# Second half of a two-layer perceiver kernel: a new place for the context keys, the context values, the gates and six expert banks, and attention by pairs of tiles

## The chip, the cores and the metric

The kernel runs on one core of a Trainium2 chip. The metric is device time in microseconds (us): the median of repeated runs, 1844.35 us before the change.

## What is computed

32 sequences of 64 tokens with 256 features (2048 rows) pass two layers; each layer adds a cross attention, an attention and a feed-forward, each on a layer-normalised input. The first cross attention (over 1601 context rows) is the kernel's first half and is not touched. The rest, the second half, is, for each group of 512 rows:

```python
x = x + attn0(ln(x))            # within a sequence, one head, width 256
x = x + W2(gelu(W1 ln(x)) * mask_of_best_4_of_16_blocks)
# L1 cross attention, 16 heads of 16, causal, over the first 64 context rows
k, v = split(context @ Wkv.T); x = x + (softmax(mask(q k.T / 4)) v) @ Wout.T
x = x + attn1(ln(x))            # one shared head, width 128
w, sel = top_k(ln(x) @ Wr, 2)   # 8 experts, two kept
for e in range(8): x = x + gate[e] * (ln(x) @ We[e] + be[e])
```

## The kernel before

The rows stand as 4 groups g of 512 (GT = 4 tiles of 128 rows). `part_two` walks them two at a time: step i handles groups 2i and 2i+1 (r = 0 and 1), and there are two steps. In a step each engine runs, in program order and for r = 0 then r = 1, five parts: attention 0, feed-forward, cross attention, attention 1, experts. Nothing plans the order: each engine has its hand-written instruction list, and semaphores tie the lists together. There are 8 PSUM banks, assigned by constants (line 784 on).

**Normalising.** Only VectorE normalises. `normalise_other(part, r)`, first in each part of its list, makes the rows that TensorE needs next (the other r of the same part, or r = 0 of the next one), after that group's previous part has been added to x. TensorE turns them (`turn_next`, line 1329), and ScalarE copies the turned columns. GpSimd adds a bias row to x once such rows are ready (`add_row`, line 1039).

**Cross attention.** TensorE makes the keys (line 1443, banks 5 and 6), then, when the previous part is added to x (`banks_free(2, r)`), the values (line 1447, banks 7, 2, 3, 4), then the queries (line 1454). ScalarE copies keys (L1110), values (L1117, two instructions for each bank) and queries (L1122). SyncE spreads the keys over a zeroed tile `wide_k` with 16 DMAs (L1010), 8 for each key chunk c, and then loads the context of the next group (L1003) once the values exist. Then come 8 score steps n (tile n // 2, chunk n % 2): scores (L1465), mask and maximum on VectorE (L1248, L1251), subtraction on GpSimd (L1044), exp on ScalarE (L1129), and, two and three steps later, transposes (L1474), their copy (L1126) and the value products (L1487). Step 0 needs chunk 0 of `wide_k`, step 1 chunk 1. VectorE divides (L1237, L1240), TensorE turns the result (L1493) and multiplies it by the output weight (L1500).

**Attention.** Projections (L1357), values (L1362), scores (L1372); mask, maximum, scale on VectorE (L1189, L1191, L1192); four exps (L1086), one for each tile, then one signal; four transposes into bank 1 (L1378), one copy of them (L1089), four products (L1384) in banks 2 and 3, added to x (L1201).

**Experts.** Router (L1513), then for each tile t four pairs of experts into banks 3 to 6 (L1521). From t = 1 on a bank waits until VectorE has added both experts of the pair before it there (L1291). After t = 0 TensorE waits for the gates, turns them into bank 7 (L1527), waits for ScalarE's copy (L1140) and makes the gated expert bias in banks 0 and 1 (L1531), which VectorE adds (L1298). VectorE normalises (L85 to L100) before it makes the gates (L1272 to L1283).

**Feed-forward.** Router into bank 0, eight hidden chunks (L1405) through banks 3 and 4 with a Gelu each (L1097), the block mask spread through banks 5 and 6 (L1416), and the output products (L1411).

Of the kernel before, what the change touches and what calls it, by code (L numbers as in the profile page):

```python
# [12 lines left out]
P = 128  # L13
# [17 lines left out]
GT = 4  # L31
# [764 lines left out]
ROUTER_BANK = 0  # L796

# [21 lines left out]
def part_two(nc, a, out_dram, x_res, ident, own):  # L819
# [5 lines left out]
    with ExitStack() as ctx:  # L825
# [234 lines left out]
        def _(act):  # L1060
# [6 lines left out]
            def step(i, is_last):  # L1067
# [5 lines left out]
                def attention(s, r):  # L1073
                    n = 4 * i + 2 * s + r
                    lins = 4 - 2 * s
                    if r == 0:
                        wait_in(act, f"att{s}_in")
                    before = 12 * i + (8 + 2 * r if s else 4 * r)
                    for c in range(lins):
                        act.wait_ge(lin_ready, before + c + 1)  # L1080
                        act.activation(lin[:, c, :], bank[LIN_BANKS[c]][:, :], ACT.Identity, bias=att_b[s][:, c:c + 1]).then_inc(lin_copied, 1)
                    act.wait_ge(vals_ready, 2 * n + 1)
                    act.activation(vals[:, 0:2, :].rearrange("p t d -> p (t d)"), bank[6][:, :], ACT.Copy).then_inc(vals_copied, 1)
                    act.wait_ge(att_steps, ATT_STEPS * n + 3)
                    for t in range(GT):
                        last = act.activation(att_p[:, t, :], masked[:, t, :], ACT.Exp, bias=att_shift[:, t:t + 1], scale=SCALE[s], accum_out=att_sum[:, t:t + 1])  # L1086
                    last.then_inc(att_exp, 1)
                    act.wait_ge(att_turned, n + 1)
                    act.activation(att_pt[:, :], bank[1][:, :], ACT.Copy).then_inc(att_turned_copied, 1)  # L1089
                    cols_of_next(3 * s, r)  # L1090

                def feed_forward(r):

                    g = 2 * i + r
                    for c in range(HC):
                        act.wait_ge(hidden_ready, HC * g + c + 1)
                        act.activation(hidden[:, c, :], bank[3 + c % 2][:, :], ACT.Gelu).then_inc(gelu_done, 1)  # L1097
                        if c == HC - 2:
                            act.wait_ge(keep_turned, g + 1)
                            act.activation(keep_t[:, :], bank[7][0:NB0, :], ACT.Copy).then_inc(keep_copied, 1)  # L1100
                    cols_of_next(1, r)

                def cross_attention(r):

                    g = 2 * i + r
                    if r == 0:
                        wait_in(act, "cross_in")
                    for c in range(2):
                        act.wait_ge(xk_ready, 2 * g + c + 1)
                        act.activation(xk[:, c, :, :].rearrange("p b s -> p (b s)"), bank[5 + c][:, :], ACT.Copy).then_inc(xk_copied, 1)  # L1110
                    if r == 0:
                        act.wait_ge(pair_v_const, 16)
                    for k in range(4):
# [6 lines left out]
                    for c in range(2):  # L1120
                        act.wait_ge(xq_ready, 2 * g + c + 1)
                        act.activation(xq[:, c, :], bank[c][:, :], ACT.Copy).then_inc(xq_copied, 1)  # L1122
# [37 lines left out]
        def _(dve):  # L1160
            square = "p (t i j) -> p t i j"
            def step(i, is_last):
# [18 lines left out]
                def attention(s, r):  # L1181
# [13 lines left out]
                    dve.wait_ge(att_exp, n + 1)  # L1195
# [67 lines left out]
                def mix_experts(r):  # L1263

                    g = 2 * i + r
                    normalise_other(4, r)
# [17 lines left out]
                    for t in range(GT):  # L1284
                        for e in range(NE):
# [5 lines left out]
                            dve.scalar_tensor_tensor(out=x_tile(g, t), in0=bank[3 + e // 2][:, D * (e % 2):D * (e % 2) + D], scalar=gate[:, t, e:e + 1],  # L1291
                                                     in1=x_tile(g, t), op0=ALU.mult, op1=ALU.add).then_inc(expert_added, 1)
                        if t == 0:
# [6 lines left out]
                            dve.wait_ge(gate_bias_added, g + 1)  # L1300
                    dve.wait_ge(expert_added, GT * NE * (g + 1))
# [18 lines left out]
        def _(pe):  # L1320
# [11 lines left out]
            def step(i, is_last):  # L1332
# [13 lines left out]
                def attention(s, r):  # L1346
# [41 lines left out]
                def feed_forward(r):  # L1388
# [10 lines left out]
                    banks_free(1, r)  # L1399

# [24 lines left out]
                    pe.wait_ge(keep_copied, g + 1)  # L1425
                    for c in range(2):
# [9 lines left out]
                def cross_attention(r):  # L1436

                    g = 2 * i + r
                    if r == 0:
                        wait_in(pe, "cross_in")  # L1440
                    pe.wait_ge(first_in, 16 * g + 16)
                    for c in range(2):
                        pe.matmul(bank[5 + c][:, :], x_wk[:, P * c:P * c + P], ctx_first[:, :, 0, :], start=True, stop=True).then_inc(xk_ready, 1)
                    banks_free(2, r)
                    for k in range(4):
                        for b2 in range(2):
                            last = pe.matmul(bank[XV_BANKS[k]][:, D * b2:D * b2 + D], ctx_first[:, 2 * k + b2, :, :].rearrange("p e s -> p (e s)"), x_wv[:, :],
                                             start=True, stop=True)
                        last.then_inc(xv_ready, 1)
                    take_cols(2, r)  # L1450
                    yt = y_t[r]
                    for c in range(2):
                        for k in range(2):
                            last = pe.matmul(bank[c][:, :], x_wq[:, k, P * c:P * c + P], yt[:, k, :], start=(k == 0), stop=(k == 1))
                        last.then_inc(xq_ready, 1)
                    for n in range(SM + 3):
# [19 lines left out]
                        if n >= 3:  # L1476
# [3 lines left out]
                            if m == 0:  # L1480
                                pe.wait_ge(pair_v_done, 4 * g + 4)
# [7 lines left out]
                            last.then_inc(xo_ready, 1)  # L1489
                    pe.wait_ge(xo_done, GT * g + GT)  # L1490
# [6 lines left out]
                    pe.wait_ge(xot_by_dve, g + 1)  # L1497
                    for t in range(GT):
# [5 lines left out]
                def mix_experts(r):  # L1504
# [11 lines left out]
                    for t in range(GT):  # L1516
                        for e2 in range(NE // 2):
                            if t > 0:
                                pe.wait_ge(expert_added, GT * NE * g + NE * (t - 1) + 2 * e2 + 2)
                            for k in range(2):  # L1520
                                last = pe.matmul(bank[3 + e2][:, :], yt[:, k, tile(t)], experts[:, k, 2 * e2:2 * e2 + 2, :].rearrange("p e d -> p (e d)"),  # L1521
                                                 start=(k == 0), stop=(k == 1))
                            last.then_inc(expert_ready, 1)
                        if t == 0:
                            pe.wait_ge(gate_steps, GATE_STEPS * g + GATE_STEPS)
                            for t1 in range(GT):
                                last = pe.transpose(bank[7][0:NE, tile(t1)], gate[:, t1, :], ident[:, :])  # L1527
                            last.then_inc(gate_turned, 1)
                            pe.wait_ge(gate_copied, g + 1)
                            for t1 in range(GT):  # L1530
                                last = pe.matmul(bank[t1 // 2][:, D * (t1 % 2):D * (t1 % 2) + D], gate_t[:, tile(t1)], expert_b[:, :], start=True, stop=True)  # L1531
                            last.then_inc(gate_bias_ready, 1)
                        if t == GT - 2:
# [162 lines left out]
```

## Time and profile before

| | us |
|---|---|
| median of 3 runs | 1844.35 |
| lowest, highest | 1842.70, 1846.18 |
| the profiled execution | 1843.79 |
| its span | 1842.0 |
| first half of the span | to about 1262 |
| step i = 0, i = 1 of the second half | about 1263 to 1555, 1555 to 1842 |

The profile lists busy time of the engines (PE is TensorE, PEld its weight loads, DVE VectorE, ACT ScalarE, POOL GpSimd, SPq the DMA issues of SyncE). A wait in brackets is the time in which the engine had nothing to do just before the instruction, and who ended it.

### The profile page before, as it was taken

The page shows a single profiled execution, that of the slowest core. Times are in us where ns is not written, and L with a number is a line of the kernel's source. Part 1 is how long each engine was busy: PE and PEld are TensorE (multiplying, and loading weights), DVE is VectorE, ACT ScalarE, POOL GpSimd, SP SyncE. Part 2 cuts the span into 40 slices and gives each one's busy share as a digit, 9 for nine tenths or more (in the row PEclk, how much of TensorE's full clock was granted, in tenths as well). Part 3 has the DMA queues.
Part 4 walks back from the last instruction along what each step waited for, and adds up shares of the span by engine and source line. Part 5 has one row for each costly group of instructions (what it writes and reads, how often), then busy time and mean ns, then how long its engine had stood idle before and what let it go on. Part 6 is the DMA issues. An engine that isn't in the chain of part 4 may idle for free. (4 is left out here: it accounts for less than half of the span.)

```text
span 1842.0 us, 25775 instructions
## 1 busy us (share of the span) xinstructions
PE 1706.0 (93%) x8386; PEld 750.7 (41%) x8386; DVE 1088.6 (59%) x1744; ACT 739.3 (40%) x1357; POOL 1120.0 (61%) x494
## 2 busy tenths in 40 slices
PE   8479999999999999999999999977998899998888
PEld 7322332332333333323323323325654644565544
DVE  4355675676576576576566666535445666545565
ACT  1235545454554555455455455432223301314310
POOL 0178999999999999999999999862002201001200
PEclk9679999999999999999999999988998999999999
DMA  7311111211111111121121110004001000001000
GB/s 245 116 35 54 51 34 38 64 34 34 56 43 37 50 50 37 37 62 37 34 65 37 34 57 29 23 0 160 1 12 24 1 12 12 1 1 20 11 1 23
DMA packets 56219, 76.87 MB, mean 42 GB/s; under 512 B 19818, under 2 KB 43506, under 8 KB 55108
## 3 DMA queue, kind: packets, MB, share of 16 engines
q1 hardware_dynamic: 56164, 76.15, 14.1%
q8 instruction: 33, 0.54, 0.1%
q14 instruction: 22, 0.18, 0.0%
HBM read 34.89 MB, written 2.10 MB: 20 GB/s over the span
## 5 line engine op out<-in xcount | busy, mean ns | idle before, releaser
L308 POOL TENSOR_TENSOR sums<-sums,probs 128x1024 f32<-128x1024 f32 (+1 forms) x352 | 872.3, 2478 | 33.7 <-ACT probs L367 6.9
L412 DVE TENSOR_REDUCE maxes<-m_bank 128x1 f32<-128x801 f32 (+1 forms) x512 | 482.3, 983 | 388.8 <-PE m_bank L509 388.0
L367 ACT ACTIVATE probs<-s_bank 128x512 f32<-128x512 f32 (+1 forms) x832 | 474.5, 599 | 448.5 <-PE s_bank L530 435.0
L541 PE MATMUL v_bank<-probs,kv 128*64 128x512 f32 (+1 forms) x1664 | 408.8, 609 | 0.0
L527 PE MATMUL s_bank<-q_both,k_both 128*128 128x512 f16 (+1 forms) x832 | 324.3, 390 | 16.7 <-ACT probs L367 13.4
L530 PE MATMUL s_bank<-q_shift,k_one 65*128 65x512 f16 (+1 forms) x832 | 318.2, 382 | 1.6 <-DMA q_shift<-shift_row 1.6
L527 PEld LDWEIGHTS s_bank<-q_both,k_both 128*128 128x128 f16 (+1 forms) x832 | 81.0, 97 | 351.6 <-ACT probs L367 209.1
L1044 POOL TENSOR_TENSOR xs<-xs,xmax 128x512 f32<-128x512 f32 x32 | 33.4, 1042 | 296.1 <-DVE xmax L1251 296.1
L541 PEld LDWEIGHTS v_bank<-probs,kv 128*64 128x64 f32 (+1 forms) x1664 | 100.0, 136 | 204.8 <-issue 154.4
L509 PE MATMUL m_bank<-k_one,q_max 64*128 64x512 f16 (+2 forms) x512 | 134.0, 343 | 22.0 <-DVE maxes L412 20.4
L509 PE MATMUL m_bank<-k_both,q_max 64*128 64x512 f16 (+2 forms) x512 | 134.1, 343 | 0.0
L421 DVE RECIPROCAL w_bank<-w_bank 128x512 f32<-128x512 f32 x32 | 107.4, 3356 | 28.3 <-PE w_bank L550 28.3
L1521 PE MATMUL bank<-experts,y_t 128*128 128x512 f32 x256 | 117.0, 614 | 0.0
L308 POOL TENSOR_TENSOR sums<-probs 128x1024 f32<-128x1024 f32 x32 | 75.1, 2347 | 45.4 <-ACT probs L367 45.4
L1039 POOL TENSOR_TENSOR x_res<-x_res,att_row 128x1024 f32<-128x1024 f32 x8 | 18.9, 2360 | 136.7 <-DVE y L100 136.7
L284 POOL TENSOR_TENSOR kv_next<-products 128x832 f32<-128x832 f32 x32 | 62.4, 1948 | 58.6 <-DVE products L397 58.6
L397 DVE TENSOR_TENSOR products<-raw,turns 128x1664 f32<-128x1664 f32 x32 | 88.1, 2753 | 2.3 <-POOL kv_next L284 2.1
L530 PEld LDWEIGHTS s_bank<-q_shift,k_one 65*128 65x128 f16 (+1 forms) x832 | 83.0, 100 | 15.3 <-DMA q_shift<-shift_row 2.1
L1291 DVE SCALAR_TENSOR_TENSOR x_res<-bank,gate,x_res 128x256 f32<-128x256 f32 x128 | 62.0, 484 | 43.9 <-PE bank L1521 40.3
L509 PEld LDWEIGHTS m_bank<-k_one,q_max 64*128 64x128 f16 x512 | 28.5, 94 | 131.8 <-issue 74.4
L289 POOL TENSOR_TENSOR k_split<-kv_next,k_split 128x832 f16<-128x832 f32 x32 | 56.7, 1771 | 34.7 <-ACT k_split L330 34.7
L1065 ACT ACTIVATE y_t<-bank 128x512 f32<-128x512 f32 x40 | 22.0, 597 | 134.3 <-PE bank L1329 134.3
(155 smaller groups left out, 1900.2 us busy)
## 6 DMA issues: line engine op xcount, KB each, us to landing
kv<-kv_next SPq DMA_DIRECT2D x32, 416.0 KB, 2.9
raw<-in_ctx SPq DMA_DIRECT2D x32, 384.0 KB
q_both<-q_hi SPq DMA_DIRECT2D x128, 64.0 KB, 2.1
wo<-in_wo SPq DMA_DIRECT2D x2, 2048.0 KB, 12.7
q_max<-q_hi SPq DMA_DIRECT2D x32, 128.0 KB, 2.4
k_one<-k_both SPq DMA_DIRECT2D x32, 128.0 KB, 2.2
q_shift<-q_lo SPq DMA_DIRECT2D x64, 64.0 KB, 2.0
k_one<-k_both SPq DMA_DIRECT2D x32, 72.1 KB, 1.9
```

The lines of the kernel that those rows point to most:

```text
L284: pool.tensor_tensor(kv_next[j][:, :, :].rearrange(halves, e=2), products[:, :, 0, :].rearrange(halves, e=2), products[:, :, 1, :].rearran ...
L308: pool.tensor_tensor(sums[j][0:rows(k), :, :], before[0:rows(k), :, :], probs[k % RING][0:rows(k), :, :], ALU.add).then_inc(sum_added, 1)
L367: act.activation(probs[k % RING][0:n_rows, half, :], s_bank[u % 2][0:n_rows, :], ACT.Exp).then_inc(exp_done, 1)
L397: dve.tensor_tensor(products[:, :, :, :], raw[j][:, :, :].unsqueeze(2).broadcast_to([P, KT, 2, DC]), turns[:, :, :, :], ALU.mult).then_inc ...
L412: dve.tensor_reduce(maxes[:, g, part:part + 1], m_bank[r][:, 0:end - first], AX.X, ALU.max).then_inc(max_taken, 1)
L421: dve.reciprocal(w_bank[:, :], w_bank[:, :]).then_inc(inverted, 1)
L509: last = pe.matmul(m_bank[r][:, col:col + w], q_max[j][of, 2 * pair:2 * pair + 2, :].rearrange("p h s -> p (h s)"), k_rows[of, keys], star ...
L527: pe.matmul(out, k_both[j][:, keys], q_both[j][:, heads, :].rearrange("p h s -> p (h s)"), start=True, stop=False)
L530: pe.matmul(out, k_one[j][0:DC + 1, keys], q_shift[j][0:DC + 1, heads, :].rearrange("p h s -> p (h s)"), start=False, stop=True).then_inc( ...
L541: last = pe.matmul(v_bank[DC * half:DC * half + DC, :], kv[j][0:rows(t), t, :], probs[t % RING][0:rows(t), half, :], start=(t == 0), stop= ...
L1291: dve.scalar_tensor_tensor(out=x_tile(g, t), in0=bank[3 + e // 2][:, D * (e % 2):D * (e % 2) + D], scalar=gate[:, t, e:e + 1], in1=x_tile( ...
L1521: last = pe.matmul(bank[3 + e2][:, :], yt[:, k, tile(t)], experts[:, k, 2 * e2:2 * e2 + 2, :].rearrange("p e d -> p (e d)"), start=(k == 0 ...
```

## The change

Keys of group 2i are made within the feed-forward of r = 1, and keys of group 2i+1 at the end of the score steps of group 2i. The values follow behind score steps 0 and 1, and ScalarE places them between its first exps. VectorE's `normalise_other(4, r)` moves from before the gates to behind the first tile's experts and the bias. The pairs of experts go round six banks. The attention's exp, transposes, copy and products are signalled two tiles at a time, and the transposes use banks 1 and 0.

```diff
+EXPERT_BANKS = (3, 4, 5, 6, 2, 7)
 # ScalarE, attention
-                    last.then_inc(att_exp, 1)
-                    act.wait_ge(att_turned, n + 1)
-                    act.activation(att_pt[:, :], bank[1][:, :], ACT.Copy).then_inc(att_turned_copied, 1)
+                        if t % 2:
+                            last.then_inc(att_exp, 1)
+                    for h in range(2):
+                        two = slice(2 * P * h, 2 * P * h + 2 * P)
+                        act.wait_ge(att_turned, 2 * n + h + 1)
+                        act.activation(att_pt[:, two], bank[1 - h][:, two], ACT.Copy).then_inc(att_turned_copied, 1)
+                def copy_keys(g, banks):
+                    for c in range(2):
+                        act.wait_ge(xk_ready, 2 * g + c + 1)
+                        act.activation(xk[:, c, :, :].rearrange("p b s -> p (b s)"), bank[banks[c]][:, :], ACT.Copy).then_inc(xk_copied, 1)
 # ScalarE, feed_forward, ahead of the Gelus
+                    if r == 1:
+                        copy_keys(2 * i, XS_BANKS)
 # ScalarE, cross_attention: queries copied, then place_values(0), then the steps
                     for n in range(SM + 2):
...
                             act.activation(xp[n % 2][:, :], xs[n % XR][:, :, :].rearrange("p h s -> p (h s)"), ACT.Exp, scale=float(HD) ** -0.5).then_inc(xp_done, 1)
+                        if n < 3:
+                            place_values(n + 1)
+                    if r == 0:
+                        copy_keys(g + 1, XOUT_BANKS)
 # VectorE, mix_experts
-                    normalise_other(4, r)
...
                             dve.wait_ge(gate_bias_added, g + 1)
+                            normalise_other(4, r)
 # TensorE, attention
-                    pe.wait_ge(att_exp, n + 1)
                     for t in range(GT):
-                        last = pe.transpose(bank[1][:, tile(t)], att_p[:, t, :], ident[:, :])
-                    last.then_inc(att_turned, 1)
-                    pe.wait_ge(att_turned_copied, n + 1)
+                        if t % 2 == 0:
+                            pe.wait_ge(att_exp, 2 * n + t // 2 + 1)
+                        last = pe.transpose(bank[1 - t // 2][:, tile(t)], att_p[:, t, :], ident[:, :])
+                        if t % 2:
+                            last.then_inc(att_turned, 1)
...
+                        if t % 2 == 0:
+                            pe.wait_ge(att_turned_copied, 2 * n + t // 2 + 1)
+                def keys_of_context(g, banks):
+                    pe.wait_ge(first_in, 16 * g + 16)
+                    if banks is XOUT_BANKS:
+                        pe.wait_ge(pair_v_done, 4 * g)
+                    for c in range(2):
+                        pe.matmul(bank[banks[c]][:, :], x_wk[:, P * c:P * c + P], ctx_first[:, :, 0, :], start=True, stop=True).then_inc(xk_ready, 1)
 # TensorE, feed_forward: ahead of the hidden chunks
+                    if r == 1:
+                        wait_in(pe, "cross_in")
+                        keys_of_context(2 * i, XS_BANKS)
 # ... and ahead of the first spread_blocks
+                    if r == 1:
+                        pe.wait_ge(xk_copied, 4 * i + 2)
 # TensorE, cross_attention: keys and values gone from its head; in the steps
-                            if m == 0:
-                                pe.wait_ge(pair_v_done, 4 * g + 4)
+                            if m in (0, 2, 6):
+                                pe.wait_ge(pair_v_done, 4 * g + (2, 3, 3, 4)[m // 2])
...
+                        if n == 1:
+                            values_of_context()
+                        if n == SM and r == 0:
+                            keys_of_context(g + 1, XOUT_BANKS)
...
+                    if r == 0:
+                        pe.wait_ge(xk_copied, 2 * g + 4)
 # TensorE, mix_experts
+                    def expert_pair(m):
+                        t, e2 = divmod(m, NE // 2)
+                        if m >= len(EXPERT_BANKS):
+                            pe.wait_ge(expert_added, GT * NE * g + 2 * (m - len(EXPERT_BANKS)) + 2)
...
+                    for m in range(GT * NE // 2):
+                        expert_pair(m)
+                        if m == NE // 2 - 1:
                             pe.wait_ge(gate_steps, GATE_STEPS * g + GATE_STEPS)
...
+                        if m == NE // 2:
                             pe.wait_ge(gate_copied, g + 1)
...
+                        if m == NE // 2 * (GT - 1) - 1:
                             pe.wait_ge(gate_bias_added, g + 1)
                             turn_next(4, r)
```

## Rows read from the trace of the kernel before

**Rows 1.** The page's first part: busy time, share of the span, instructions
```profile
PE 1706.0 (93%) x8386; PEld 750.7 (41%) x8386; DVE 1088.6 (59%) x1744; ACT 739.3 (40%) x1357; POOL 1120.0 (61%) x494
```
**Rows 2.** Stage by stage: stretch, length, busy PE, PEld, DVE, ACT, POOL, PEclk, DMA
```profile
1368.00:1407.30 39.30, 33.55 (x254) 19.26 (x253) 21.79 (x59) 17.44 (x32) 8.34 (x8) 0.96 0.13 21
1407.30:1447.20 39.90, 33.93 (x253) 19.77 (x253) 21.07 (x56) 16.16 (x31) 10.68 (x9) 0.91 0.12 21
1381.90:1385.50 3.60, 3.57 (x9) 0.90 (x9) 1.38 (x2) 0.00 (x0) 0.07 (x1) 0.53 0.17 58
1476.10:1514.60 38.50, 36.17 (x101) 18.05 (x100) 25.10 (x72) 1.90 (x4) 0.00 (x0) 0.91 0.00 1
1514.60:1555.40 40.80, 36.24 (x101) 17.99 (x100) 27.02 (x71) 1.90 (x4) 2.34 (x1) 0.92 0.04 13
1487.80:1495.00 7.20, 7.20 (x13) 4.15 (x14) 4.01 (x8) 0.00 (x0) 0.00 (x0) 0.53 0.00 0
1767.90:1804.80 36.90, 34.57 (x101) 16.95 (x101) 25.19 (x72) 1.90 (x4) 0.00 (x0) 0.95 0.00 1
1660.20:1699.70 39.50, 33.08 (x253) 20.38 (x252) 21.61 (x59) 17.66 (x32) 8.34 (x8) 0.96 0.12 21
1699.70:1740.10 40.40, 34.69 (x253) 20.99 (x253) 21.07 (x56) 16.26 (x31) 10.67 (x9) 0.92 0.10 14
```
**Rows 3.** Groups of instructions by line, second half: busy us, mean ns, idle before
```profile
L1465 PE MATMUL bank<-wide_k,xq 128*64 128x512 f32 x128 | 38.3, 693 | 15.3 <-DMA wide_k<-lin 15.3
...
L1378 PE MATMUL bank<-ident,att_p 128*128 128x128 f32 x32 | 5.3, 287 | 10.3 <-ACT att_p L1086 10.3
```
**Rows 4.** Timeline of a cross attention (i = 0, r = 0): start, us, instructions
```profile
1368.01 1.98 PE L1443 MATMUL bank<-ctx_first,x_wk 64*128 64x512 f32 x4
...
1369.85 10.39 SPq L1010 DMA_DIRECT2D wide_k<-lin  x16
...
1373.38 3.70 PE L1454 MATMUL bank<-y_t,x_wq 128*128 128x512 f32 x8
...
1374.10 1.38 DVE L100 TENSOR_SCALAR y<-x_res,mv,root 128x256 f32<-128x256 f32 x4
...
1381.93 3.62 PE L1465 MATMUL bank<-wide_k,xq 128*64 128x512 f32 x8 [3.85 <-DMA wide_k<-lin]
```
**Rows 5.** Timeline of an attention (i = 1, attention 0, r = 0)
```profile
1568.12 0.39 ACT L1086 ACTIVATE att_p<-masked,att_shift 128x128 f32<-128x128 f32 x1
...
1569.42 0.66 PE L1378 MATMUL bank<-ident,att_p 128*128 128x128 f32 x4 [0.86 <-ACT att_p L1086]
...
1570.77 1.99 PE L1384 MATMUL bank<-vals,att_pt 128*128 128x256 f32 x8 [0.69 <-ACT att_pt L1089]
```
**Rows 6.** Timeline of the experts, i = 0: VectorE at r = 0, GpSimd and VectorE at r = 1
```profile
1477.31 1.08 DVE L85 BATCH_NORM_STATS2 stats<-x_res 128x6 f32<-128x256 f32 x3
...
1483.03 0.19 DVE L1272 COPY logits<-bank 128x32 f32<-128x32 f32 x1
...
1486.28 0.19 DVE L1283 TENSOR_TENSOR gate<-gate,ginv 128x32 f32<-128x32 f32 x1
...
1522.05 2.34 POOL L1039 TENSOR_TENSOR x_res<-x_res,att_row 128x1024 f32<-128x1024 f32 x1 [65.47 <-DVE y L100]
1522.22 2.21 DVE L1274 TENSOR_TENSOR gate<-logits,top 128x32 f32<-128x32 f32 x1
```
**Rows 7.** Timeline of TensorE in the last experts (i = 1, r = 1)
```profile
1804.84 1.85 PE L1513 MATMUL bank<-router,y_t 128*128 128x8 f32 x16
...
1814.77 1.99 PE L1531 MATMUL bank<-expert_b,gate_t 8*128 8x256 f32 x8 [0.68 <-ACT gate_t L1140]
1816.69 20.87 PE L1521 MATMUL bank<-experts,y_t 128*128 128x512 f32 x48
```
**Rows 8.** Timeline of attention 1 (i = 0, r = 0), VectorE beside GpSimd
```profile
1453.97 0.69 DVE L1189 TENSOR_TENSOR masked<-bank,block_mask 128x512 f32<-128x512 f32 x1
1454.23 2.35 POOL L1039 TENSOR_TENSOR x_res<-x_res,att_row 128x1024 f32<-128x1024 f32 x1 [13.78 <-DVE y L100]
```

More of the change, by code:

```diff
@@ L1105, in cross_attention, with place_values @@
                     g = 2 * i + r
-                    if r == 0:
-                        wait_in(act, "cross_in")
                     for c in range(2):
[L1109 to L1113, printed above, removed]
+                        act.wait_ge(xq_ready, 2 * g + c + 1)
+                        act.activation(xq[:, c, :], bank[c][:, :], ACT.Copy).then_inc(xq_copied, 1)
+                    def place_values(k):
                         act.wait_ge(xv_ready, 4 * g + k + 1)
@@ L1119, in cross_attention @@
                         last.then_inc(pair_v_done, 1)
-                    for c in range(2):
-                        act.wait_ge(xq_ready, 2 * g + c + 1)
-                        act.activation(xq[:, c, :], bank[c][:, :], ACT.Copy).then_inc(xq_copied, 1)
+                    if r == 0:
+                        act.wait_ge(pair_v_const, 16)
+                    place_values(0)
                     for n in range(SM + 2):
@@ L1194, in attention @@
                     dve.tensor_copy(vals[:, 2:4, :].rearrange("p t d -> p (t d)"), bank[7][:, :]).then_inc(vals_by_dve, 1)
-                    dve.wait_ge(att_exp, n + 1)
+                    dve.wait_ge(att_exp, 2 * n + 2)
                     steps.then(dve.reciprocal(att_inv[:, :], att_sum[:, :]))
@@ L1290, in mix_experts @@
                                 dve.wait_ge(expert_added, GT * NE * g + m)
-                            dve.scalar_tensor_tensor(out=x_tile(g, t), in0=bank[3 + e // 2][:, D * (e % 2):D * (e % 2) + D], scalar=gate[:, t, e:e + 1],
+                            dve.scalar_tensor_tensor(out=x_tile(g, t), in0=bank[EXPERT_BANKS[m // 2 % len(EXPERT_BANKS)]][:, D * (e % 2):D * (e % 2) + D], scalar=gate[:, t, e:e + 1],
                                                      in1=x_tile(g, t), op0=ALU.mult, op1=ALU.add).then_inc(expert_added, 1)
@@ L1438, in cross_attention @@
                     g = 2 * i + r
[L1439 to L1449, printed above, removed]
                     take_cols(2, r)
@@ L1455, in cross_attention, with values_of_context @@
                         last.then_inc(xq_ready, 1)
+                    def values_of_context():
+                        banks_free(2, r)
+                        for k in range(4):
+                            for b2 in range(2):
+                                last = pe.matmul(bank[XV_BANKS[k]][:, D * b2:D * b2 + D], ctx_first[:, 2 * k + b2, :, :].rearrange("p e s -> p (e s)"), x_wv[:, :],
+                                                 start=True, stop=True)
+                            last.then_inc(xv_ready, 1)
                     for n in range(SM + 3):
@@ L1497, in cross_attention @@
                     pe.wait_ge(xot_by_dve, g + 1)
+                    if r == 0:
+                        pe.wait_ge(xk_copied, 2 * g + 4)
                     for t in range(GT):
@@ L1515, in mix_experts @@
                     banks_free(4, r)
[L1516 to L1524, printed above, removed]
+                    def expert_pair(m):
+                        t, e2 = divmod(m, NE // 2)
+                        if m >= len(EXPERT_BANKS):
+                            pe.wait_ge(expert_added, GT * NE * g + 2 * (m - len(EXPERT_BANKS)) + 2)
+                        for k in range(2):
+                            last = pe.matmul(bank[EXPERT_BANKS[m % len(EXPERT_BANKS)]][:, :], yt[:, k, tile(t)],
+                                             experts[:, k, 2 * e2:2 * e2 + 2, :].rearrange("p e d -> p (e d)"), start=(k == 0), stop=(k == 1))
+                        last.then_inc(expert_ready, 1)
@@ L1525, in mix_experts @@
+                    for m in range(GT * NE // 2):
+                        expert_pair(m)
+                        if m == NE // 2 - 1:
                             pe.wait_ge(gate_steps, GATE_STEPS * g + GATE_STEPS)
-                            for t1 in range(GT):
-                                last = pe.transpose(bank[7][0:NE, tile(t1)], gate[:, t1, :], ident[:, :])
+                            for t in range(GT):
+                                last = pe.transpose(bank[7][0:NE, tile(t)], gate[:, t, :], ident[:, :])
@@ L1528, in mix_experts @@
                             last.then_inc(gate_turned, 1)
+                        if m == NE // 2:
                             pe.wait_ge(gate_copied, g + 1)
-                            for t1 in range(GT):
-                                last = pe.matmul(bank[t1 // 2][:, D * (t1 % 2):D * (t1 % 2) + D], gate_t[:, tile(t1)], expert_b[:, :], start=True, stop=True)
+                            for t in range(GT):
+                                last = pe.matmul(bank[t // 2][:, D * (t % 2):D * (t % 2) + D], gate_t[:, tile(t)], expert_b[:, :], start=True, stop=True)
@@ L1532, in mix_experts @@
                             last.then_inc(gate_bias_ready, 1)
-                        if t == GT - 2:
+                        if m == NE // 2 * (GT - 1) - 1:
                             pe.wait_ge(gate_bias_added, g + 1)
```

## The prediction

> **What bounds the kernel now.** I read the page first, then the second half stage by stage, then the idle time of TensorE by line, then timelines of one stage of each kind. TensorE is busy for 93% of the span [rows 1], so time can go only where it stands idle, runs at its lower clock level, or does work that is not needed; the change drops no work. In the stages [rows 2] the reader is to see two things: each stage is longer than its busy PE, by 2.3 to 6.4 us, and the granted clock is below 1.00 in all of them. The idle time has names. The second score step waits for the keys to be spread, 15.3 us over four cross attentions [rows 3]; the attention's transposes wait 10.3 us for the exps [rows 3] and its products 0.69 us each for the copy [rows 5]; the experts wait for the gates. Behind a long wait the clock is at 0.53 to 0.50 of full, which is the level of 1.2 GHz: after 3.85 us of idleness eight score matmuls took 3.62 us [rows 4], in the stretch with 0.53 [rows 2]; after the wait for the gates it is 0.53 again for 7.2 us [rows 2].
>
> **Attention, eight times.** Removed: the wait of the first two transposes for the last two exps, and half of the copy. An exp lies 0.39 us behind the one before it [rows 5]. ScalarE is in order, so the first half copy still stands behind all four exps. The last exp ends at about 1569.4 (its transposes start at 1569.42), and the products at 1570.77 [rows 5]: 1.4 us. Now the first pair is turned in that time already, and half a copy of 128x256 stands between. No row has it; the exp of 128x128 is 0.39, and the gap that the whole copy makes for TensorE is 0.69 [rows 5]. I take 0.4, as it is fixed cost for the most part, so products start 0.45 us behind the exps: 0.95 us less. The second copy (0.4) hides behind the first two products (half of 1.99). 8 x 0.95 = **7.6 us**, between 4 (a half copy costs a whole one) and 9. Attention 1 stays bound by VectorE normalising the other group ahead of the mask; that chain starts at the products too, so it moves along with them.
>
> **Cross attention, four times.** They last 39.3, 39.9, 39.5 and 40.4 us, 159.1 together [rows 2].
> - *The stalls go from r = 0.* The 16 key DMAs take SyncE 10.39 us, and TensorE goes on 12.1 us after their start (1369.85 to 1381.93) [rows 4]. For r = 0 they now lie beside some 30 us of feed-forward. For r = 1 the copies stand behind the last transposed copy on ScalarE, about 7 us ahead of that group's first query matmul; 12.1 less 7 is 5.1, with the copies' own 0.6 a chunk some 5.8, against 4.6 at which step 1 could begin (queries 3.63, step 0 0.95). So 1.2 us of wait stay, twice. Removed 15.3, given back 2.4.
> - *The keys.* Four matmuls at the queries' pace (3.63 us for eight) are 1.8 us. They leave the head of all four stages (7.2), two go into the feed-forward in full (3.6), where TensorE has no idle time to hide them, and two stand ahead of the last transposes of r = 0, where some 0.8 us of waiting for the last exp cover them: 1.0 each, 2.0. ScalarE's two copies ahead of the Gelus (1.2) are covered by the two hidden chunks' matmuls; the banks 5 and 6 are free since the r = 0 mask. SyncE is idle there. The context load leaves some 14 us ahead of its first user: no cost.
> - *A new late one.* In r = 0 VectorE normalises the other group until 1375.48, 7.5 us into the stage [rows 4]. So far the scores came later; now they are there at 4.6, with the values filling TensorE until 10. Mask and maximum (1.4), subtraction (1.05), exp (0.65) end at 10.7, so the first transposes wait 0.7 and the first value products another 0.7, because two of the value placements stand ahead of that copy on ScalarE. 1.5 us, twice; in r = 1 normalising began earlier (0.7, twice): 4.4.
> - *The clock.* (1 - PEclk) x length is 1.6 + 3.6 + 1.6 + 3.2 = 10 us [rows 2]. Some 2 of it lie in idle time. Of the other 8 I take 6 back, since small waits remain.
>
> 159.1 - 15.3 + 2.4 - 7.2 + 3.6 + 2.0 + 4.4 - 6 = 143.0: **16.1 us**, between 9 (waits of r = 1 whole, clock not back) and 21 (all clock back, no late mask).
>
> **Experts, four times.** The last one shows what the stage is without a normalisation ahead of the gates: from the router (1804.84) to the end of its matmuls (1816.69 + 20.87) 32.7 us, with the gates ready in time and only 0.68 for the gate copy [rows 7]. That copy now has a pair of experts in front of it. The others have one turn more (0.87): 32.7 - 0.68 + 0.87 = 32.9. They last 38.5, 40.8 and 36.9 [rows 2], so 5.6 + 7.9 + 4.0, and 0.7 in the last: **18.2 us**. It includes the half clock behind the wait (0.53 over 7.2 us, 3.4 us [rows 2]). The cover: gates take 3.45 us (1483.03 to 1486.47) from the router on, TensorE's first four pairs 6.9, so they are in time. The moved normalisation takes 5.7 us (1477.31 to 1483.03) [rows 6]; it now starts about 14.3 us into the stage, behind the bias, and ends at 20.1; queued behind it on VectorE are all further adds, and pair 4's is done at 21.1. TensorE with six banks first wants that bank at 21.3, for pair 10. So nothing is lost, by a margin of 0.2 us; afterwards VectorE (1.0 a pair) gains on TensorE (1.74, from 20.87 for twelve [rows 7]). The turn behind pair 11 needs its rows at 24.8: in time. Bounds: 9 (half clock stays) to 18.5.
>
> A port is shared, too. In i = 0, r = 1 GpSimd's bias row follows the normalisation and has so far stretched a small VectorE tensor_tensor to 2.21 us beside its own 2.34 [rows 6], while a mask with one operand in PSUM took its usual 0.69 [rows 8]. Now expert adds lie there, one operand in PSUM; nearest is the mask, so 0; the far end is 2.0 us, once. The Trainium skill (SBUF — State Buffer, Who interferes with whom) says that a VectorE instruction with at most one SBUF input, outside the two-port modes, does not contend with GpSimd. Trace and rule agree; were the stretched row the one to go by, the sum would be 2.0 us higher.
>
> **The sum.** 7.6 + 16.1 + 18.2 = 41.9. Against the profiled execution, 1843.8 (span 1842.0), that is 1801.9; the median of the runs is 0.6 above it. I say **1801 us**.
>
> **Rivals.**
> - *The keys of r = 1 still stop step 1.* For it: the copies stand last in ScalarE's steps, and SyncE needs 10.39 us whatever happens [rows 4]. Against: they start some 8 us earlier than now. If the whole stall and its slow clock stay, 2 x (4.1 - 1.2 + 1.6) = 9: 1810. Chance 0.12.
> - *The lower clock stays.* For it: small waits remain in the cross attentions. Against: the last experts ran with one of 0.68 [rows 7]. 6 + about 10 in the experts: 1817. Chance 0.12.
> - *VectorE becomes the bound in the experts,* at pair 4's add behind the normalisation, where the margin is 0.2 us. If the 5.7 us are exposed in three stages, 17: 1818. Chance 0.06.
> - *Slower than before.* One mechanism: the clock drops in the cross attentions' score steps and stays low, since TensorE now enters them with a late mask and goes from bank to bank in short bursts. TensorE is busy there for 135 us [rows 2]; at 1.2 GHz for half of it, 67 us are lost: 1868. It decides from 42 / 135 = 31% on. Against: the same steps run at 0.96 and 0.91 now, with stalls three times as long. Chance 0.02. The Trainium skill (TensorE: Matmul & The Clock Gate, A second HAM failure mode: psum-queue depth-cycling) has this rule: with PSUM banks cycled through, TensorE idles so briefly and often that its clock oscillates. By it the experts' six banks would suffer too; the trace, with the last experts cycling four banks at a steady 1.74 us a pair [rows 7], does not bear it out.
> - *It does not do what it says:* gates first helps nothing since TensorE waits for a bank, keys early nothing since a later wait ends last; the time stays. The rows name the gates and the DMA as what ended the waits, so 0.01.
>
> **How the numbers follow.** The forecast has 0.67, with its bounds 1790 to 1812: the terms' good ends together give 4 to 7 us less than 1801, and one bad end of the clock or the keys 9 more. The first rival lies within. Left out are most of the second, the third and the slower one, 0.18 in all. Range 1790 to 1812. About 0.2% (3.7 us) is what a measurement of this kernel can tell from no change. All cases but the last two are faster: 0.97 faster, 0.01 same, 0.02 slower.
>
> **What would show it.** Right: no wait for the keys in r = 0 and about 1 us in r = 1, cross attentions of about 34 to 35 us and a feed-forward of r = 1 of 37; no wait of TensorE for gates, experts of 32.9 with PEclk 1.00; products of the attention about 0.45 us behind the last exp. Wrong: a wait at L1465 of 3 us or more in r = 1, PEclk under 0.95 in the new stages, TensorE waiting in the experts for an add at pair 10, or a half copy as long as the whole.

## The result

1796.19 us (1790.52 to 1798.72) against 1845.13 us for the kernel before: ratio 0.9732, 95% interval 0.9705 to 0.976. The profiled execution took 1798.72 us, its span 1796.3 us; it is the slowest of the four. The same kernel measured again gave 1794.23 us, ratio 0.9726 (0.9704 to 0.9748). So the gain is 48.9 and 50.2 us by the medians and 45.1 us by the two profiled executions, on which the accounts below rest.

Stage by stage, the profile after: stretch, length, busy PE, PEld, DVE, ACT, POOL, then PEclk. The rows answer to [rows 2].

```profile
1330.00:1368.90 38.90, 38.18 (x137) 22.50 (x137) 17.30 (x43) 7.52 (x13) 0.00 (x0) 0.96 0.10 14
1368.90:1402.90 34.00, 31.72 (x254) 18.85 (x253) 21.57 (x59) 17.13 (x32) 8.34 (x8) 1.00 0.09 17
1402.90:1436.30 33.40, 30.05 (x250) 18.10 (x249) 20.88 (x56) 14.97 (x29) 10.66 (x9) 1.00 0.09 17
1462.10:1494.80 32.70, 32.70 (x102) 16.43 (x101) 25.06 (x73) 1.90 (x4) 0.00 (x0) 1.00 0.00 1
1494.80:1527.50 32.70, 32.70 (x101) 16.36 (x100) 24.82 (x71) 1.90 (x4) 2.35 (x1) 1.00 0.05 16
1632.30:1666.30 34.00, 31.72 (x253) 18.85 (x252) 21.57 (x59) 17.13 (x32) 8.34 (x8) 1.00 0.08 16
1666.30:1700.40 34.10, 30.05 (x249) 18.12 (x248) 20.89 (x56) 14.97 (x29) 10.66 (x9) 1.00 0.06 9
1727.10:1759.80 32.70, 32.70 (x102) 16.42 (x101) 25.04 (x73) 1.90 (x4) 0.00 (x0) 1.00 0.00 1
```

The reader is to see lengths and the clock. The cross attentions fell from 39.3, 39.9, 39.5, 40.4 us to 34.0, 33.4, 34.0, 34.1, and the three expert stages from 38.5, 40.8, 36.9 to 32.7 each, in which TensorE is busy without a gap. All of these are at PEclk 1.00. (The last expert stage, not in the rows, went from 37.2 to 36.4 us.) The first row is a feed-forward of r = 1 with the keys in it: 38.9 us at 0.96, where it was 35.3 us at 1.00. The waits of TensorE in the second half are now these (engine, line, who ended it, us in total, times, longest):

```profile
PE bank L1393 <- ACT att_p L1087: 6.5, 11, 1.6
...
PE bank L1526 <- DVE vals L1254: 3.5, 4, 0.9
PE bank L1494 <- DMA wide_k<-lin: 3.0, 2, 1.8
PE bank L1439 <- DVE wo L1235: 2.9, 4, 0.7
PE bank L1503 <- ACT xp L1139: 2.9, 4, 0.8
PE bank L1516 <- ACT xpt L1136: 1.9, 4, 0.6
```

The 15.3 us for the keys [rows 3] are 3.0, both waits in r = 1; the 10.3 us for the exps [rows 3] are 6.5; the waits for gates, gate copy and attention copy are gone. L1516 is a new one: value products that wait for the copy of their transposes, which on ScalarE stands behind a placement of values.

### The profile page after: what moved, and what is told of

It reads as the page before. It is cut to its first block and busy times, and to the rows that moved or that the text cites. A ratio compares the mean times of both kernels' runs of the same rounds, so it can differ in the third digit from the quotient of the medians.

```text
span 1796.3 us, 25786 instructions
## 1 busy us (share of the span) xinstructions
PE 1691.9 (94%) x8386; PEld 743.6 (41%) x8386; DVE 1085.2 (60%) x1744; ACT 739.2 (41%) x1365; POOL 1120.1 (62%) x494
## 3 DMA queue, kind: packets, MB, share of 16 engines
q1 hardware_dynamic: 56164, 76.15, 14.3%
## 5 line engine op out<-in xcount | busy, mean ns | idle before, releaser
L1045 POOL TENSOR_TENSOR xs<-xs,xmax 128x512 f32<-128x512 f32 x32 | 33.4, 1042 | 275.8 <-DVE xmax L1265 275.8
L509 PE MATMUL m_bank<-k_one,q_max 64*128 64x512 f16 (+2 forms) x512 | 133.3, 341 | 21.7 <-DVE maxes L412 20.1
L1558 PE MATMUL bank<-experts,y_t 128*128 128x512 f32 x256 | 113.1, 595 | 0.0
L1040 POOL TENSOR_TENSOR x_res<-x_res,att_row 128x1024 f32<-128x1024 f32 x8 | 18.9, 2358 | 118.2 <-DVE y L100 118.2
```

Of the source, the lines that this page charges most:

```text
L509: last = pe.matmul(m_bank[r][:, col:col + w], q_max[j][of, 2 * pair:2 * pair + 2, :].rearrange("p h s -> p (h s)"), k_rows[of, keys], star ...
L1558: last = pe.matmul(bank[EXPERT_BANKS[m % len(EXPERT_BANKS)]][:, :], yt[:, k, tile(t)], experts[:, k, 2 * e2:2 * e2 + 2, :].rearrange("p e ...
```

## Where the time went, over all profiles

Each line adds up the lengths of the 8, 4, 4 and 4 stages of a kind in the second half, taken stage by stage as above. "slow" is the sum of length x (1 - PEclk): at most what the lower clock level costs, since part of it lies in idle time. The last column is the ratio of times to the kernel before, with its interval.

```
kernel          attn   ffn  cross  experts   all   slow   ratio
before         128.0 141.0  159.1   153.4   581.5  23.1   1
x_before       128.0 141.0  159.1   153.5   581.6  23.1   1.001  (0.9997, 1.0023)
after          120.3 146.5  135.5   134.5   536.8   7.1   0.9732 (0.9705, 0.976)
a_same (after) 119.2 146.5  134.4   134.6   534.7   4.4   0.9726 (0.9704, 0.9748)
x_att          120.2 141.0  161.1   156.9   579.2  27.7   0.9981 (0.9964, 0.9998)
x_experts      127.2 141.0  160.8   134.5   563.5  15.3   0.9903 (0.9873, 0.9933)
x_cross        128.5 148.2  135.4   152.5   564.6  16.4   0.9937 (0.9905, 0.9969)
x_keys_early   127.2 149.9  143.8   157.9   578.8  24.8   0.9981 (0.9953, 1.0008)
x_vals_late    126.8 141.0  189.2   155.2   612.2  46.8   1.0199 (1.0177, 1.022)
x_filled       128.5 141.0  167.3   154.7   591.5   9.2   1.0064 (1.0041, 1.0086)
a_four_banks   119.1 146.5  135.5   149.1   550.2  11.1   0.9844 (0.9822, 0.9865)
a_gates_late   120.2 148.2  135.7   148.0   552.1  14.8   0.9816 (0.978, 0.9853)
a_copy_first   119.7 148.2  134.1   134.5   536.5   9.0   0.974  (0.9716, 0.9764)
a_both         120.2 146.5  130.1   134.6   531.4   6.1   0.9727 (0.9707, 0.9748)
```

The whole change: attention -7.7, feed-forward +5.5, cross attention -23.6, experts -18.9, together 44.7 us; the remaining 1.0 us of the spans' 45.7 lies ahead of the second half. Of the 44.7, 16.0 are "slow".

## The experiments

**The parts alone.** x_att is the kernel before with the attention's edits alone, x_experts with those of the experts alone (`EXPERT_BANKS`, `expert_pair`, the moved `normalise_other(4, r)`), x_cross with those of keys and values alone.

> The kernel before with the attention by tile pairs alone. Theory (the sum of idle time and half clock that each part removes, parts independent): 0.95 to 1.0 us in each of eight attentions, 7.6 to 8 us less, the products starting 0.45 us behind the last exp. Rival (what is given back is mostly half-clock time, which the parts win only together): 3 us or less, with PEclk in the stages unchanged.

> The kernel before with the gates first and the six banks alone. Theory: all expert stages but the last at 32.7 us, 18 us less in all, and no wait of TensorE for the gates. Rival (a later wait takes their place, an add behind the moved normalisation, or the clock stays low): 10 us or less.

> The kernel before with the early keys and the late values alone. Theory: cross attentions of 34 us, the feed-forwards of r = 1 longer by 1.8 us or somewhat more, 16 to 20 us less; x_att, x_experts and x_cross together come to the whole change, 43 to 49 us. Rival: the three sum to clearly less than the whole, under 38 us, as they help one another.

Each part did its work in its own stages: attention -7.8 (x_att), experts -18.9 to 134.5 (x_experts), cross attention -23.7 and feed-forward +7.2 (x_cross). By the ratios x_att gained 3.5 us, where 7.6 to 8 were expected, x_experts 17.9 and x_cross 11.6 (16 to 20 expected), together 33.0 against 49.4 for the whole. How large the gap is depends on the measure: by the medians it is 3.7 + 19.6 + 15.7 = 39.1 against 48.9, by the one profile of each 2.3 + 18.0 + 16.9 = 37.2 against 44.7. The sum is clearly less than the whole by each; the stated bound of 38 is met by two of the three. In the profiles most of what is missing is in x_att: 5.5 us, in cross attentions and experts, which it does not touch; x_experts loses 0.9 so and x_cross nothing (16.9 against 16.5 in its own stages). The profile of x_cross is its fastest execution, 1823.22 us at a mean granted clock of 0.974; its other four took 1825.7 to 1836.01 us at 0.971 to 0.966. The timeline of TensorE in x_att, first cross attention, beside [rows 4]:

```profile
1373.54 1.08 PE L1484 MATMUL bank<-wide_k,xq 128*64 128x512 f32 x4
1378.46 3.68 PE L1484 MATMUL bank<-wide_k,xq 128*64 128x512 f32 x8 [3.84 <-DMA wide_k<-lin]
1382.07 1.12 PE L1493 MATMUL bank<-ident,xp 128*128 128x128 f32 x4
1383.12 1.11 PE L1484 MATMUL bank<-wide_k,xq 128*64 128x512 f32 x2
```

The wait is the same (3.84, before 3.85), but the lower clock lasts longer behind it: transposes that take 0.66 us at the full clock still take 1.12. The stage is 40.1 us at 0.91, where it was 39.3 at 0.96. The four old cross attentions took 39.3, 39.9, 39.5 and 40.4 us in the kernel before, 40.1, 40.8, 41.2 and 39.0 in x_att, and 40.1, 40.7, 41.0 and 39.0 in x_experts, though none of their instructions differs. At the full clock the first would be 37.6 (39.3 less 3.62 - 1.94 for the eight matmuls behind the wait), so the slow stretch in this stage, behind one and the same stall, cost 1.7 us in one kernel and 2.5 in the other. The third is not as clean: x_att waits 0.61 us more there, ahead of step 0. Nor does the clock always fall right behind the wait. In the third cross attention of the kernel before it was still at 1.00 in the matmuls behind it, and fell 18 us later:

```profile
1674.05 1.94 PE L1465 MATMUL bank<-wide_k,xq 128*64 128x512 f32 x8 [3.72 <-DMA wide_k<-lin]
```

**x_before: which stages fall.**

> The kernel before itself, for a second profile. Theory (which stage falls to the lower clock differs between executions of one kernel, so the gains of parts measured alone don't add up to that of the whole): the same attention stages within 0.3 us where PEclk is 1.00, but two or more cross or expert stages differing by 1.5 us or more from the first profile, with PEclk to match. Rival (the clock falls at fixed places for a given kernel): all stages as in the first profile.

The forecast of this run failed: the second profile has all twenty stages within 0.1 us of the first, and PEclk within 0.01. That two profiles agree doesn't show that the places are fixed, though. x_experts runs the same instructions as the kernel before up to the first experts, and its profile differs well ahead of them: the first stage took 18.7 us at 0.92, not 20.1 at 0.86, and the first cross attention 40.1 at 0.91, not 39.3 at 0.96. Of the kernel after, two profiles differ too: the first attention 1 stage of i = 1 took 14.3 us at 0.93 in one, 13.3 at 1.00 in the other. And executions without a profile have at least their mean granted clock on record: 0.966 to 0.970 for the kernel before, whose times spread from 1833 to 1850 us, but 0.963 to 0.974 for x_keys_early below, with 1849.83 and 1823.21 us at the ends. The measurements were made on different chips, and nothing here tells the chip from the single execution. So the theory is open, not refuted.

**Keys against values.** x_keys_early is x_cross with the values where they were; x_vals_late is the kernel before with the values alone moved:

```diff
 # x_keys_early, against x_cross: TensorE and ScalarE at the head of the stage
+                    values_of_context()
                     queries_of_rows()
...
-                        if n == 1:
-                            values_of_context()
+                    for n in range(4):
+                        place_values(n)
 # x_vals_late, against x_cross: keys back at the head, for both r
+                    keys_of_context(g, XS_BANKS)
                     take_cols(2, r)
```

> As x_cross, but the values stay ahead of the queries and all are placed ahead of the exps, as in the kernel before. Theory A (the early keys are the whole gain; moving the values only trades a wait of 1 to 1.6 us for the last part's addition at the stage's head against the late mask of r = 0 and the rest of the key wait of r = 1): within 4 us of x_cross. Theory B (the values behind the first scores carry a good part of the gain): 6 us or more slower than x_cross.

> The kernel before with the values behind the first scores alone; the keys are still made at the stage's head. Theory: the spreading of the keys (12.1 us from the copy) now has only the queries in front of it, so the wait ahead of step 1 grows by the values' 3.6 us to 7 to 8 us, four times: about 14 us slower than the kernel before (10 to 18). Rival (the values are useful work wherever they stand, and the wait is for something else than the spreading): no change or faster.

x_keys_early was about 8 us slower than x_cross by the ratios, 11.5 by the medians and 14 by the profiles. The intervals overlap a little (0.9953 to 1.0008 and 0.9905 to 0.9969), but nine of its ten runs, 1837.03 us and up, are slower than all five of x_cross. That favours theory B. The tenth took 1823.21 us at a clock of 0.974, just what the fastest of x_cross took at 0.974: much of what tells the two apart is the clock. Of the 14 us between the profiles 8.4 are in the cross attentions, and 5.4 in the experts, where the two kernels don't differ. Its timeline of TensorE at the head of the second cross attention shows why:

```profile
1401.77 2.32 PE L1530 MATMUL bank<-x_wo,xq 128*128 128x256 f32 x10
1404.88 4.71 PE L1476 MATMUL bank<-x_wv,ctx_first 64*128 64x256 f32 x16 [0.79 <-DVE x_res L1269]
1409.52 6.04 PE L1468 MATMUL bank<-y_t,x_wq 128*128 128x512 f32 x8
...
1419.87 0.66 PE L1500 MATMUL bank<-ident,xp 128*128 128x128 f32 x4 [1.43 <-ACT xp L1136]
```

With nothing ahead of them the values wait 0.79 us (1.5 in r = 0) for VectorE's addition, a wait that the keys or queries hide in the other kernels, and values and queries run in good part at the lower clock: 4.64 + 5.97 us where 3.6 + 3.6 is the full rate. I had priced the waits and left the clock out. So the two edits belong together, as far as these runs tell.

x_vals_late shows what moving the values costs where keys are still made at the head:

```profile
1367.32 3.70 PE L1461 MATMUL bank<-y_t,x_wq 128*128 128x512 f32 x8
1374.13 1.08 PE L1482 MATMUL bank<-wide_k,xq 128*64 128x512 f32 x4 [3.11 <-DMA wide_k<-lin]
1379.28 1.98 PE L1482 MATMUL bank<-wide_k,xq 128*64 128x512 f32 x4 [4.07 <-DMA wide_k<-lin]
```

The direction was right: 3.11 + 4.07 = 7.2 us of waiting, as expected (7 to 8), now split over both steps. The size was not: 1.0199 is 36.7 us slower (34.8 by the medians), not 14. The profile, 30.7 us longer in its stages, splits it: the waits for the keys grew from 15.3 to 27.5 us, 12.2 more, and the other 18.5 go with "slow", which grew from 23.1 to 46.8; all four cross attentions ran at 0.82.

**The experts' two edits.** a_four_banks is the kernel after with `EXPERT_BANKS = (3, 4, 5, 6)`, a_gates_late has `normalise_other(4, r)` at the head of `mix_experts` again.

> The kernel after with the experts' pairs on the four banks 3 to 6. Theory: VectorE's normalisation (5.7 us behind the bias) keeps pair 4's add until 21.1 us into the stage, and TensorE wants its bank for pair 8 at about 18: a wait of some 3 us in three of the four stages, 8 to 12 us slower than the kernel after, more if the clock falls behind it. Rival (the gates first are the whole gain, six banks are not needed): within 2 us of the kernel after.

> The kernel after with the normalisation ahead of the gates again; six banks stay. Theory: the gates come some 1.8 us (r = 0) to 4 us (r = 1) late for their turn behind pair 3, three stages; the gate copy stays covered by pair 4. 6 to 16 us slower than the kernel after, the upper part if the clock falls. Rival (the six banks cover it): within 2 us.

Both edits are needed. With four banks, 1.18 points of the time are lost (0.9844 against 0.9726 of a_same), 22 us, more than the 8 to 12 expected; 15.5 by the profiles. In the timeline of TensorE pair 8 waits for the add, where I had placed it:

```profile
1472.80 5.42 PE L1558 MATMUL bank<-experts,y_t 128*128 128x512 f32 x12
1481.20 8.83 PE L1558 MATMUL bank<-experts,y_t 128*128 128x512 f32 x16 [2.99 <-DVE x_res L1304]
```

2.99 us, three times, 9.0 in all; the sixteen matmuls behind it take 8.83 us, not 7.03, the lower clock again. With the gates late the turn waits for them, and in r = 1 what follows runs at half speed (bias products 3.78 us, not 1.99; the stage 42.6 us at 0.84):

```profile
1509.27 1.01 PE L1567 MATMUL bank<-ident,gate 128*8 128x128 f32 x4 [3.89 <-DVE gate L1297]
1510.08 3.62 PE L1558 MATMUL bank<-experts,y_t 128*128 128x512 f32 x4
1513.63 3.78 PE L1572 MATMUL bank<-expert_b,gate_t 8*128 8x256 f32 x8
```

It cost 0.9 points (0.9816 against 0.9726), 17 us, just above the 6 to 16 expected; 17.4 by the profiles.

**Filling the idle time.** x_filled is the kernel before with matmuls whose result is overwritten, ahead of two waits:

```diff
+                                if n == 1:
+                                    pe.wait_ge(xk_copied, 2 * g + 2)
+                                    for f in range(8):
+                                        pe.matmul(bank[XS_BANKS[1]][:, :], x_wq[:, f % 2, 0:P], yt[:, f % 2, :], start=True, stop=True)
                                 pe.wait_ge(wide_placed[n], 16 * HPC * (g + 1))
...
+                            for f in range(0 if is_last and r == 1 else 4 + 4 * r):
+                                pe.matmul(bank[2][:, :], yt[:, f % 2, tile(0)], experts[:, f % 2, 0:2, :].rearrange("p e d -> p (e d)"), start=True, stop=True)
                             pe.wait_ge(gate_steps, GATE_STEPS * g + GATE_STEPS)
```

> The kernel before with idle time filled: eight matmuls (3.5 us) whose result is overwritten ahead of the wait for the second key chunk, and four (r = 0) or eight (r = 1) ahead of the wait for the gates, in three expert stages. No stall that ends a stage gets shorter. Theory A (a part of what the whole change gained was the lower clock behind these waits, and it goes wherever TensorE has no idle time): granted clock 1.00 in most cross and expert stages, cross attentions of 37 to 38 us, experts of 35 to 38 us, 10 to 20 us less than the kernel before. Theory B (the lower clock is no matter of idle time there, or costs nothing): the same time or, with the extra matmuls, more.

It was slower, 1.0064. The size of the filler was my mistake: a matmul on these operands stands in the trace as two instructions, so eight take 7.1 us, not 3.5, and overrun the wait of 3.85 by more than 3 us. The clock did what theory A says in five of the seven filled stages: three cross attentions are 41.4 to 41.5 us at 1.00 and two expert stages 36.8 and 40.3 at 1.00; the fourth cross attention is 42.9 at 0.96 and the third expert stage 38.5 at 0.96.

```profile
1376.50 1.08 PE L1469 MATMUL bank<-wide_k,xq 128*64 128x512 f32 x4
1377.51 7.13 PE L1466 MATMUL bank<-y_t,x_wq 128*128 128x512 f32 x16
1384.58 1.94 PE L1469 MATMUL bank<-wide_k,xq 128*64 128x512 f32 x8
```

Behind the filler, steps 1 and 2 take 1.94 us; behind the wait they took 3.62 [rows 4]. Over all stages "slow" went from 23.1 to 9.2 us. So most of the lower clock goes when these waits are filled. That filling gains time was not shown, and with the right size it wasn't tried.

Waits are not the whole of it. In the kernel after, the clock fell in the feed-forward of r = 1 though TensorE had no wait at all in the 21 us before; the last was of 0.72 us, ahead of 1312.19. Stretches of the kernel after, laid out as above, and the hidden chunks' matmuls, which take 12.11 us at the full clock:

```profile
1333.00:1334.00 1.00, 1.00 (x3) 0.26 (x2) 0.82 (x7) 0.74 (x2) 0.00 (x0) 0.93 0.00 0
1334.00:1335.00 1.00, 1.00 (x2) 0.48 (x2) 0.83 (x6) 0.44 (x1) 0.00 (x0) 0.50 0.00 1
...
1333.74 13.98 PE L1433 MATMUL bank<-y_t,w 128*128 128x512 f32 x28
```

It isn't the same in all kernels with the keys there: this stage of i = 0 took 37.2 us at 1.00 in x_cross and 40.6 at 0.92 in a_copy_first, which up to there runs the instructions of the kernel after. What brings this fall about stays open.

**Beyond the change.** a_same is the kernel after; its 1790.16 to 1795.95 us are in the expected range. a_copy_first copies the keys of r = 1 ahead of the last transposes' copy; a_both also moves three placements:

```diff
+                        if n == SM + 1 and r == 0:
+                            copy_keys(g + 1, XOUT_BANKS)
                         if n >= 2:
...
-                        if n < 3:
-                            place_values(n + 1)
+                        if n in (0, 3, 4):
+                            place_values((0, 3, 4).index(n) + 1)
```

> The kernel after itself, once more, beside the next two. 1790 to 1799 us; the spread among its own runs shows how much the clock's half-rate stretches vary.

> The kernel after with ScalarE copying the keys of r = 1 ahead of its copy of the last transposes, not behind it. Theory: the spreading of these keys starts 1.2 to 1.4 us earlier, so the wait of 1.15 and 1.85 us ahead of step 1 in r = 1 goes to 0 to 0.6 us: 2 to 3 us less. Rival (the wait is set by something else, the landing or SyncE's load of the context): the wait stays.

> As a_copy_first, and the value placements of banks 2, 3, 4 stand behind exps 0, 3 and 4 and no longer behind 0, 1 and 2. Theory: the first value products no longer wait 0.6 us (r = 0) and 0.3 us (r = 1) for their copy behind a placement: 1 to 2 us less than a_copy_first. Rival: the next thing in the chain (the late mask) keeps them back and nothing changes.

The waits went as expected: those for the keys and, in a_both, for the value products are gone from the profile, and in a_both the four cross attentions came from 134.4 to 130.1 us. The times don't show it: 1797.25 and 1793.53 us beside 1794.23, intervals that overlap. 4 us is no more than these kernels' own spread of 4 to 11 us, part of which is slow clock elsewhere (4.4, 9.0 and 6.1 us in the three profiles). Neither is shown to beat the kernel after.

## Why the prediction was right

- **The sum.** Forecast 1801, range 1790 to 1812, measured 1796.2. Against the profiled execution I had 41.9 us less; it is 45.1, of which 1.0 lies ahead of the second half, where I had forecast nothing. By the medians the gain is 48.9, 7 us more than the sum; about 4 of these are only the choice of execution, since the profiled one of the kernel after is its slowest and that of the kernel before 1.3 us under its median.
- **Attention.** 7.6 forecast, 7.7 measured. Transposes of the second pair start at 1276.56, behind the last exp, and the products 0.36 us later (0.45 forecast, 1.35 in [rows 5]); a half copy takes 0.36 to 0.38 us (0.4 forecast). Some luck is in the total: in attention 1 of r = 0 the clock gave 1 us in i = 0 (15.3 us at 0.93 to 13.3 at 1.00) and took it back in i = 1 (14.3 at 1.00 to 14.3 at 0.93).
- **Cross attention with the feed-forward.** 16.1 forecast, 18.1 measured. The waits of r = 1 were 1.15 and 1.85 us (1.2 forecast); the late mask cost r = 0 0.61 + 0.63 us (1.5 forecast) and r = 1 0.34 (0.7). The term that was most off is the clock: I took 6 of 8 us back in these stages; all came back, PEclk is 1.00 in the four. But the feed-forwards of r = 1 grew by 5.5 us together where 3.6 were forecast: 1.9 us were paid for the keys in each, and 1.7 more in i = 0, where the clock fell; no step had foreseen that place. So misses of 2.0 and 1.2 us (clock, late mask) one way and of 1.9 and 0.6 (feed-forward, waits of r = 1) the other way partly cancel, and 1.3 us have no name.
- **Experts.** 18.2 forecast, 18.9 measured, 32.7 us a stage (32.9 forecast). The margin of 0.2 us at pair 10 held, and was used up: VectorE finished pair 4 21.3 us into the stage (21.1 forecast), and TensorE's weight load for pair 10 was released by that very add, 0.15 us behind its pace, without a gap in the matmuls:

```profile
1516.12 0.46 PEld L1558 LDWEIGHTS bank<-experts,y_t 128*128 128x128 f32 x2 [0.39 <-DVE x_res L1304]
```

  a_four_banks shows the same arithmetic from the other side, a wait at pair 8 of 2.99 us where 21.1 - 18 = 3.1 had been worked out.
- **The shared port.** Ten expert adds beside GpSimd's bias row took 5.25 us (0.525 each, as always), so nothing was stretched:

```profile
1515.06 5.25 DVE L1304 SCALAR_TENSOR_TENSOR x_res<-bank,gate,x_res 128x256 f32<-128x256 f32 x10
1515.33 2.35 POOL L1040 TENSOR_TENSOR x_res<-x_res,att_row 128x1024 f32<-128x1024 f32 x1 [69.54 <-DVE y L100]
```

  The trace agrees with the Trainium skill (SBUF — State Buffer, Who interferes with whom): one SBUF input, no contention.
- **The rivals.** The keys of r = 1 stop step 1 for 1 to 2 us, not 4 (1.13 and 0.77 in a_same). The lower clock did not stay. The slower case, a clock that falls in the score steps through bank cycling, did not come: the score steps and, with six banks, the three expert stages shown ran at 1.00, the last at 0.98.
- **What the prediction did not say,** and the runs show: measured alone, the parts come to less than the whole. Their gains in their own stages add up (7.8 + 18.9 + 16.5 = 43.2 of 44.7), but x_att lost 5.5 us of its 7.8 to stages that it leaves as they were, with more time at the lower clock. For the other two the profiles show hardly such a loss, and x_cross varies with the clock from run to run. Why a stall of 3.85 us brings 1.7 us in one kernel and 2.5 in another, and why the clock falls in the feed-forward with no stall ahead, stays open; no run here was made to tell it.

## What to carry to other kernels

Price a stall of TensorE as its idle time plus a slow stretch behind it, 1.7 and 2.5 us here for one and the same wait of some 3.85 us, and don't expect that stretch at a fixed place; an edit that makes such waits longer by 12.2 us in all cost 30.7. Work that is moved away from in front of a transfer uncovers it: make the transfer's source early first, then move the work. When a long step of another engine is moved between production and use, count how many buffers the producer fills until it is done: six banks covered it, four missed by 3 us.

## What was not expected of the hardware

The clock's share: in x_vals_late 12.2 us more of waiting came with 18.5 us more in matmuls, and x_att gained 3.5 us (0.9981) where its own stages gained 7.8. Two profiles of the kernel before put every fall of the clock in the same stages, while x_experts, with the same instructions up to the first experts, has other lengths there. And the clock fell in a feed-forward 21 us after TensorE's last wait, one of 0.72 us.
